# Value sums over eight key tiles instead of four, scores in three PSUM banks, and single products alternating with single scores

## The diff under test

Groups of eight, three score banks, halves in turn.

The value sums run over eight key tiles of the same chunk, issued right after the eighth tile's score and split in two times four, each behind the exponentials it reads. The scores go through banks 4, 5 and 7; bank 7 is shared with projections, maximum rows and transposes, which move to the ends of the eight-tile groups. Maxima are computed and reduced in halves of 512 columns, each followed by one score. The normalised chunk is transposed one chunk later (j - 2) except at the end. ScalarE's copies and normalisations move accordingly.

```diff
-WARM = 4
+OCT = 8
-NQ = NT // WARM
-PS_SLOTS = 8
+NQ = NT // OCT
+PS_SLOTS = OCT
+RING = (4, 5, 7)
-        MP = sb("MP", [P, FIRST, QT])
+        MP = sb("MP", [P, FIRST, 2 * QT])
...
-            return (4, 5, 0, 1)[t % 4] if isinstance(j, int) and j == NCH - 1 else 4 + t % 2
+            return (4, 5, 0, 1)[t % 4] if isinstance(j, int) and j == NCH - 1 else RING[t % OCT % 3]
...
+            def attend(b, j, with_out, with_turned):
+                last = isinstance(j, int) and j == NCH - 1
                 for t in range(NT):
-                    if t % WARM == 0:
-                        act.wait_ge(pv_done, b * (NCH * NQ) + j * NQ + (t // WARM + 1))
+                    if t % OCT == 0:
+                        act.wait_ge(pv_done, b * (NCH * NQ) + j * NQ + (t // OCT + 2))
                     act.wait_ge(s2_done, b * (NCH * NT) + j * NT + (t + 1))
                     nc.scalar.activation(PE_[:, t % PS_SLOTS, :], PS[:, score_bank(j, t), :], ACT.Exp).then_inc(exp_done, 1)
+                    if with_out and t == 1:
+                        copy_sums(b, j - 1)
+                    if with_turned:
+                        if t == (3 if last else 3 * OCT - 1):
+                            if not last:
+                                act.wait_ge(xnt_done, b * (2 * NCH) + j * 2 - 1)
+                                maximum_row(j + 1, PS[HC:HC + 1, 7, :])
+                            copy_xnt(b, j - 2, 0)
+                        if t == (OCT - 1 if last else NT - 1):
+                            copy_xnt(b, j - 2, 1)
...
                     if with_out:
-                        if t in (19, 21, 23, 25):
-                            normalise(b, j - 1, (t - 19) // 2)
+                        if t == (3 * OCT - 1 if last else NT - 1):
+                            for u in range(TC):
+                                normalise(b, j - 1, u)
+                    if last and t in (NT - 5, NT - 1):
+                        copy_xnt(b, j - 1, 0 if t == NT - 5 else 1)
...
+            def take_half(b, unit, h, tile, quarter, bank):
+                dve.wait_ge(s1_done, b * HALVES + unit * 2 + (h + 1))
+                nc.vector.tensor_reduce(MP[:, tile, 2 * quarter + h:2 * quarter + h + 1], PS[:, bank + h, :],
+                                        AX.X, ALU.max).then_inc(max_done, 1)
...
+                maxima(0, 4)
+                if with_out:
+                    add_layer0(b, j - 1, 0)
+                    token_statistics(b, j - 1, 0)
+                maxima(4, 8)
+                if units:
+                    join_max(b, j + 1, j * (4 * QT) + (AHEAD + 2 * QT))
...
+                if with_out:
+                    add_layer0(b, j - 1, 1)
+                    token_statistics(b, j - 1, 1)
+                maxima(8, 4 * QT)
...
+            def sums(b, j, q):
...
+                for g in range(OCT):
+                    t = OCT * q + g
+                    e = g % 4
+                    if e == 0:
+                        pe.wait_ge(exp_done, b * (NCH * NT) + j * NT + (t + 4 + 2))
+                    ins = nc.tensor.matmul(PS[e * G:(e + 1) * G, 6, :], V[:, t, :], PE_[:, t % PS_SLOTS, :],
+                                           start=(q == 0 and g < 4), stop=(q == NQ - 1 and g >= 4))
                 ins.then_inc(pv_done, 1)
...
+                for p in range(NT // 2):
+                    for h in range(2):
+                        half(p, h)
+                        scores(2 * p + h)
+                    if last:
+                        if p in (1, 3):
+                            transpose_xn(b, j - 2, p // 2)
+                        if p in (4, 6):
+                            output_projection(b, j - 1, p // 2 - 2, j * 2 - 2)
+                        if p in (13, 15):
+                            transpose_xn(b, j - 1, (p - 13) // 2)
+                    if p % 4 == 3:
+                        q = p // 4
+                        if not last:
+                            if (with_out and q < 2) or q == 2 or with_turned:
+                                pe.wait_ge(exp_done, b * (NCH * NT) + j * NT + (OCT * q + OCT))
                                 carry(pe)
+                            if with_out and q < 2:
+                                output_projection(b, j - 1, q, None)
...
+                        sums(b, j, q)
```

More of the change, by code:

```diff
@@ L33 @@
 AHEAD = FIRST * QT
-PAIRS = NT * QT
+HALVES = NT * QT * 2
 N_STEPS = 18
@@ L266, in first_window @@
             def first_window(b):
-                sp.wait_ge(s1_done, b * PAIRS + AHEAD)
+                sp.wait_ge(s1_done, b * HALVES + 2 * AHEAD)
                 for t in range(FIRST, FIRST + 4):
@@ L279, in attend @@
                 for k in range(tiles):
[L280 removed]
+                    sp.wait_ge(s1_done, b * HALVES + j * (8 * QT) + 2 * (AHEAD + (k + 1) * QT))
                     load_query(j * 4 + (FIRST + 4 + k), (FIRST + k) % 4)
@@ L441, in turn, with maximum_row @@
                             copy_xnt(b, NCH - 1, c - 5)
[L443 to L454, removed]
+            def maximum_row(j, source):
+                nc.scalar.activation(QA[0:1, bass.ds(j * CH, CH)], source, ACT.Copy).then_inc(qm_ready, 1)
@@ L473, in attention @@
-            def attention(b):
-                maximum_row(b, 0)
-                attend(b, 0, True, False)
-                with act.Fori(1, NCH - 1) as j:
+                    if with_out and t == 1:
[8 more added lines that the diff above has]
+                            copy_xnt(b, j - 2, 1)
+                    elif t == 3 * OCT - 1:
+                        act.wait_ge(mrow_done, b * 3 + j + 2)
+                        maximum_row(j + 1, PS[0:1, 7, :])
@@ new lines, in attend @@
+                    if with_out:
+                        if t == (3 * OCT - 1 if last else NT - 1):
[3 more added lines that the diff above has]
+                        copy_xnt(b, j - 1, 0 if t == NT - 5 else 1)
+            def attention(b):
+                act.wait_ge(mrow_done, b * 3 + 1)
+                maximum_row(0, PS[0:1, 7, :])
+                attend(b, 0, False, False)
+                attend(b, 1, True, False)
+                with act.Fori(2, NCH - 1) as j:
@@ L477, in attention @@
                     attend(b, j, True, True)
-                attend(b, NCH - 1, False, True)
+                attend(b, NCH - 1, True, True)
             def hidden_chunk(b, c, s):
@@ L563, in take_max @@
             def take_max(b, unit, tile, quarter, bank):
-                dve.wait_ge(s1_done, b * PAIRS + unit + 1)
+                dve.wait_ge(s1_done, b * HALVES + 2 * unit + 2)
                 if isinstance(quarter, int):
-                    where = MP[:, tile, quarter:quarter + 1]
+                    where = MP[:, tile, 2 * quarter:2 * quarter + 2]
                 else:
-                    where = MP[:, tile, bass.ds(quarter, 1)]
-                nc.vector.tensor_reduce(where, PS[:, bank:bank + 2, :], AX.XY, ALU.max).then_inc(max_done, 1)
+                    where = MP[:, tile, bass.ds(quarter * 2, 2)]
+                nc.vector.tensor_reduce(where, PS[:, bank:bank + 2, :], AX.X, ALU.max).then_inc(max_done, 2)
+            def take_half(b, unit, h, tile, quarter, bank):
+                dve.wait_ge(s1_done, b * HALVES + unit * 2 + (h + 1))
+                nc.vector.tensor_reduce(MP[:, tile, 2 * quarter + h:2 * quarter + h + 1], PS[:, bank + h, :],
+                                        AX.X, ALU.max).then_inc(max_done, 1)
             def join_max(b, j, units):
-                dve.wait_ge(max_done, b * PAIRS + units + 2)
+                dve.wait_ge(max_done, b * HALVES + units * 2 + 4)
                 nc.vector.tensor_reduce(XN[:, :, 0, HC], MP[:, 0:TC, :], AX.X, ALU.max, negate=True).then_inc(nm_ready, 1)
@@ L608, in attend, with maxima @@
             def attend(b, j, units, with_out):
[L610 to L625, removed]
+                def maxima(first, last):
+                    for u in range(first, min(last, units)):
+                        for h in range(2):
+                            take_half(b, j * (4 * QT) + (AHEAD + u), h, (u // QT + FIRST) % 4, u % QT, 2 * (u % 2))
+                maxima(0, 4)
[5 more added lines that the diff above has]
+                    join_max(b, j + 1, j * (4 * QT) + (AHEAD + 2 * QT))
+                    dve.wait_ge(nm_ready, b * NCH + j + 2)
+                if with_out:
+                    add_layer0(b, j - 1, 1)
+                    token_statistics(b, j - 1, 1)
+                maxima(8, 4 * QT)
             def attention(b):
@@ L855, in scores_for_max @@
             def scores_for_max(b, unit, slot, quarter, bank, free):
-                pe.wait_ge(max_done, b * PAIRS + unit + free)
+                pe.wait_ge(max_done, b * HALVES + 2 * (unit + free))
                 for h in range(2):
@@ L864, in scores_for_max, with scores_half @@
                     ins = nc.tensor.matmul(PS[:, bank + h, :], QC[:, slot * P:(slot + 1) * P], keys, start=True, stop=True)
```

(106 more changed lines are left out.)

12 lines of the change are left out of this document (1 added, 11 removed).

## The program it belongs to

```python
q = jnp.einsum('bhwc,cd->bhwd', tensor, w_q).reshape(b, L, DQK)
k = jnp.einsum('bhwc,cd->bhwd', tensor, w_k).reshape(b, L, DQK)
v = jnp.einsum('bhwc,cd->bhwd', tensor, w_v).reshape(b, L, DV)
scores = jnp.einsum('bqd,bkd->bqk', q, k)
beta = jax.nn.softmax(scores, axis=-1)
attn = jnp.einsum('bqk,bkd->bqd', beta, v).reshape(b, h, w, DV)
out = gamma * jnp.einsum('bhwd,dc->bhwc', attn, w_o)
return out + tensor
# then layer 1: x + sel, where sel is, in the chosen order of tokens,
# fc2(gelu(conv3(fc1(layernorm(x)))))
```

## Where the time went without the edit

| What | Value |
|---|---|
| Median of three runs | 2709.18 us (2708.84 to 2715.67) |
| The profiled execution's own time | 2723.49 us |
| Its span | 2720.6 us |
| TensorE (PE) busy | 2620.9 us, 96% |
| ScalarE (ACT) busy | 1951.7 us, 72% |
| VectorE (DVE) busy | 1879.8 us, 69% |
| Mean granted TensorE clock | 0.981 of full speed |
| Share of TensorE in the chain that ended last | 84% |

### One profiled run, no edit

How to read it: one execution, slowest core, us unless ns; L and a number is a source line. 1 busy time by engine, 2 the same in 40 slices (tenths; PEclk the granted TensorE clock), 3 DMA queues, 4 the chain that set the end, 5 groups by cost and what they waited for, 6 DMA issues and landing times.

```text
span 2720.6 us, 44533 instructions
## 1 busy us (share of the span) xinstructions
PE 2620.9 (96%) x12668; PEld 1472.3 (54%) x12668; DVE 1879.8 (69%) x2957; ACT 1951.7 (72%) x3323; POOL 405.1 (15%) x1356
## 2 busy tenths in 40 slices
PE   6999999999999999999999999999999999999978
PEld 3455465545755456554565545655466554655536
DVE  4786487865877567784777837787377783787725
ACT  3578766787578875778767777678866778667756
POOL 0012100221012210112001220022200212002220
PEclk9899999999999999999999999999999999999989
DMA  3000301003100121001210012100211002110001
GB/s 102 23 21 22 90 30 41 28 15 90 50 27 22 31 78 46 28 21 30 79 52 22 27 41 66 49 27 20 67 46 44 27 19 80 39 46 20 23 6 47
DMA packets 140931, 111.93 MB, mean 41 GB/s; under 512 B 9547, under 2 KB 135467, under 8 KB 140811
## 3 DMA queue, kind: packets, MB, share of 16 engines
q1 hardware_dynamic: 140810, 110.35, 14.2%
HBM read 51.60 MB, written 25.17 MB: 28 GB/s over the span
## 4 chain that ended last, share of the span: by engine, by line
PE 84%; ACT 8%; issue 3%; DVE 2%; POOL 1%; DMA 1%; SPq 1%; POOLq 0%; ACTq 0%; DVEq 0%; PEldq 0%
PE PS L954 21%; PE PS L918 18%; PE PS L864 17%; PE PS L1100 9%; PE PS L1064 9%; PE PS L889 3%; PE PS L904 3%; PE PS L841 3%; ACT PE_ L460 2%; PE PS L831 2%; ACT T L494 1%; POOL TMP L335 1%; ACT T L500 1%; ACT XN L422 1%; DVE MP L570 1%
## 5 line engine op out<-in xcount | busy, mean ns | idle before, releaser
L570 DVE TENSOR_REDUCE MP<-PS 128x1 f32<-128x1024 f32 (+1 forms) x1024 | 1218.7, 1217 | 368.0 <-PE PS L864 366.9
L460 ACT ACTIVATE PE_<-PS 128x512 f32<-128x512 f32 x2048 | 1108.5, 596 | 358.6 <-PE PS L954 351.1
L954 PE MATMUL PS<-QA,KA 128*128 (+1 forms) x2048 | 737.4, 440 | 22.5 <-ACT PE_ L460 21.8
L864 PE MATMUL PS<-KA,QC 128*128 128x512 f32 (+1 forms) x2048 | 665.9, 430 | 3.0 <-DVE MP L570 2.0
L954 PEld LDWEIGHTS PS<-QA,KA 128*128 128x128 f32 x2048 | 349.9, 190 | 569.1 <-ACT PE_ L460 480.4
L918 PE MATMUL PS<-PE_,V 128*32 128x512 f32 x4096 | 552.6, 612 | 0.0
L864 PEld LDWEIGHTS PS<-KA,QC 128*128 128x128 f32 x2048 | 378.2, 192 | 112.5 <-issue 30.6
L1064 PE MATMUL PS<-XNT,W 96*128 96x512 f32 (+1 forms) x768 | 344.7, 599 | 2.5 <-issue 1.9
L335 POOL TENSOR_TENSOR TMP<-ST 128x4 f32<-128x4 f32 x192 | 35.9, 203 | 1862.8 <-DVE ST L604 1862.8
L1100 PE MATMUL PS<-W,T 128*128 128x192 f32 x1536 | 271.7, 328 | 16.3 <-ACT T L500 12.1
L1100 PEld LDWEIGHTS PS<-W,T 128*128 128x128 f32 x1536 | 251.8, 190 | 40.1 <-ACT T L500 26.2
(11 more groups left out here) (87 smaller groups left out, 1660.0 us busy)
## 6 DMA issues: line engine op xcount, KB each, us to landing
XL<-in_x SPq DMA_DIRECT2D x64, 384.0 KB, 3.7
XR<-in_x SPq DMA_DIRECT2D x64, 384.0 KB, 3.4
out_x<-X SPq DMA_DIRECT2D x64, 384.0 KB, 2.6
QC<-QA SPq DMA_DIRECT2D x208, 64.0 KB, 1.8
QA<-QA SPq DMA_DIRECT2D x64, 128.0 KB, 2.4
KA<-KA SPq DMA_DIRECT2D x64, 128.0 KB, 2.4
QC<-QA SPq DMA_DIRECT2D x8, 384.0 KB, 3.6
W<-in_fc SPq DMA_DIRECT2D x2, 288.0 KB
```

The source lines that it names most:

```text
L460: nc.scalar.activation(PE_[:, t % PS_SLOTS, :], PS[:, score_bank(j, t), :], ACT.Exp).then_inc(exp_done, 1)
L570: nc.vector.tensor_reduce(where, PS[:, bank:bank + 2, :], AX.XY, ALU.max).then_inc(max_done, 1)
L864: ins = nc.tensor.matmul(PS[:, bank + h, :], QC[:, slot * P:(slot + 1) * P], keys, start=True, stop=True)
L954: nc.tensor.matmul(PS[:, score_bank(j, t), :], KA[:, t * P:(t + 1) * P], QA[:, bass.ds(j * CH, CH)], start=True, stop=True).then_inc(s2_do ...
```

## On the chip

New time over old: 0.9961, so close to no change.

The changed kernel takes 2701.45 us (median of 11 runs, 2700.29 to 2704.59) against 2712.28 us for the kernel before (11 runs, 2708.51 to 2715.67): a ratio of 0.9961, 95% interval 0.9952 to 0.9971, faster by 0.4%. The prediction was 2729 us. The profiled execution has a span of 2699.7 us at a mean granted TensorE clock of 0.991, against 2720.6 us at 0.981. The pair of profiles thus shows 21 us where the medians show 11.

What follows compares the result with a forecast made beforehand. TensorE sets the pace, partly by waiting; after the change each group is a serial chain. Per image +0.5, -1.5 and -2.3 sum to 3.3 lost, less slack 2.5; times eight 20 us: 2729 us, range 2665 to 2785.

Steps and rivals of the forecast that it cites:

- A loss of 17 to 20 us: Whole kernel: some 2.5 us lost per image, times eight images 20 us; slower by over 0.3% given chance 0.57.
- the loss of 2.3 us in the last chunk: Last chunk of each image, which has no maxima: about 25 us after the change against 22.7 before.
- four serial chains of 5.8 plus inserted copies: Last chunk: four groups of eight tiles, one after another at 5.8 us each, with inserted copies about 25 us.
- The first chunk: First chunk of each image: claimed to gain 0.5 us.
- The chain of a group: Group of eight: maximum product 0.26, score to exponential 0.53, exponentials 4.19, last four sums 1.00; about 6.1 us with hand-overs.
- Groups with an insertion: Groups with projections and transposes before the sums: 4.1 + 0.6 + 2.0 = 6.7 us, as much as before.
- The five chunks from the second to the sixth: Middle chunks of each image: about 0.3 us lost in each, 1.5 us in the five.
- The seventh: Seventh chunk of each image: claimed to change by under 0.2 us.
- The copy of the sums: ScalarE's copy of the value sums: claimed to delay exponentials by 0.5 us.
- The four normalisations: ScalarE's normalisations: claimed to delay the exponentials of the next chunk by 0.3 us.
- close to TensorE's pace: VectorE's maxima: two halves about 1.3 us against 1217 ns for 1024 columns, some 2 us more per chunk.
- The strongest other way: Three banks, half the switches: TensorE-paced groups of 5.8 us instead of 6.2, some 60 us back, 2665 us; faster 0.33.

## Review

### Why the prediction was wrong

Main cause of the measured outcome: two stretches at half TensorE clock per image are gone. Before the change TensorE waited in the first chunk of an image (0.81 and 0.20 us, for exponentials) and in the last (0.43 for an exponential and 1.44 us for the normalised tokens), and behind each of the two the granted clock fell from 2.4 to 1.2 GHz for some 3.4 us, in 15 of the 16 first and last chunks of the profiled execution. Filling just these waits of the old kernel with ten spare products gave 2700.06 us, against 2701.45 for the change and 2711 to 2712 for the old kernel. At full clock old and new order take the same time: attention of an image 209.2 and 209.3 us.

The Trainium skill, in TensorE: Matmul & The Clock Gate, section Terms, puts the cost of such throttling at the throttled time times the share of pulses withheld. For 3.4 us at half clock this is an estimate of 1.7 us. The trace comes close: one such stretch that happened in the seventh chunk of one image of the changed kernel made it 27.97 us instead of 26.34, 1.63 us more, and the fill took away 1.54 and 1.47 us. Where part of the slow stretch falls into a wait it costs less than that: with a wait of 3.26 us put into the last chunk of the changed kernel, 6.8 us at half clock came, of which 1.2 lay in the wait, and cost some 2.3 us.

Point by point:

- The direction. A loss of 17 to 20 us was forecast and a gain of 11 us measured. The range, 2665 to 2785 us, held the time. The forecast had no term for the clock. It was read from stretches of which one, the old last chunk, ran in part at half clock, and it gave the change nothing for ending that.
- The step that failed: the loss of 2.3 us in the last chunk, from "four serial chains of 5.8 plus inserted copies give about 25" set against 22.7 us for the old chunk. The 22.7 us (275.79 to 298.51) start behind the fourth exponential, while four chains cover the whole chunk. From the first exponential (273.87) to the final copy the old chunk took 24.64 us and the new one 23.87. So 1.9 us of the forecast loss come from a stretch that was cut too short, and the new chunk came out 1.1 below 25: its chain took 5.67 us and not 5.8, and the four normalisations fell wholly into ScalarE's wait. Of the old 24.64 us, some 1.5 were the half clock's. Counted in the second image from the first exponential to the end of the last, the last chunk went from 23.36 to 22.69 us, a gain of 0.67, made of 0.80 lost against the old order at full clock (21.89) and 1.47 won from the clock.
- The first chunk, forecast to gain 0.5 us, gained 2.38: 1.54 from the clock, 0.84 from the order (24.95 to 24.11).
- The chain of a group, forecast at 6.1 us for eight tiles, was right in kind and a little long: groups without an insertion take 5.90 us. With pairs of products instead of single ones they took 6.13, by just the 0.23 us of the product that then comes ahead of the first score, and the kernel 48 us more. Eight exponentials take 4.03 us there, not the 4.19 taken from the old trace.
- Groups with an insertion, forecast at 6.7 us, took 6.80 in the middle chunk that was read. The five chunks from the second to the sixth, forecast to lose 1.5 us together, lost 0.46 (135.72 to 136.18). The seventh, forecast to change by under 0.2 us, gained 0.33.
- The copy of the sums was said to delay exponentials by 0.5 us. It does: the eight exponentials it stands among take 4.51 us instead of 4.03. The four normalisations were said to delay the next chunk by 0.3 us. They don't: with three of the four left out the kernel took 2700.51 us, unchanged.
- VectorE was called close to TensorE's pace, with 1.3 us for two halves. They cost it 1.22 us, against 1.19 for the whole before, and in the middle chunks it still waits 0.3 to 1.8 us for products ahead of three groups in four.
- The strongest other way, groups of 5.8 us in which TensorE sets the pace, did not come. Its gain of 60 us was also less than its own figures give (0.4 us in 28 groups of an image, times eight images, are 90). The third bank keeps the group from growing: with two score banks the kernel took 2807.57 us. But the groups need it only to stand level with the old order.

What stays open: how much waiting brings the half clock. In the first chunk the changed kernel still waits 0.81 us for an exponential (second image) and keeps full clock; the old one waited 0.81 and 0.20 and did not. In the last chunk it waits four times, 0.28 to 0.47 us each, and keeps full clock too. And the old kernel's runs differ among themselves, 2705.51 us at a mean clock of 0.989 to 2721.61 at 0.982, so its waits bring the half clock in some executions more often than in others. The profiled one, at 2723.49 us, is among the slowest; at 1.5 us a stretch the 11 us of the medians are, by an estimate, seven or eight stretches and not fifteen, but no execution of that kind was profiled. Nor was it tried what the fourth to sixth chunks lose their 0.4 us to; by the rows it lies with the insertions.

### What to carry to other kernels

Before costing a change by an old stretch, read the granted clock of that stretch; where it falls to half, look for TensorE's waits ahead of it, and count them twice, once for themselves and once for what runs slowly behind them. Take the old and the new time of a stretch between the same two events: here a whole chunk was added up and set against a distance of rows that began after its fourth exponential. If the time of a kernel scatters with its mean clock, a few spare products in such a wait are the cheapest first trial, and they tell whether a larger change is worth its trouble. When a producer's buffers are refilled only after a whole group is consumed, the group costs first input to last output in series, and each instruction placed ahead of the first input is paid in full.

### What the runs showed of the hardware

In the last chunk of every image, a wait of 3.26 us put back into TensorE's work brought 6.8 us of half clock (3.4 in two of eight images). In the first image that cost some 2.3 us on top of the wait, and a last chunk of 22.7 us became one of 28.4. Waits far shorter did it too, 0.43 and 1.44 us within 3 us, while three waits of 0.46 us, 3.1 us apart, in the seventh chunk of the old kernel did not. The mean of 0.981 over a whole span looked harmless, and yet the hundredth between it and 0.991 was worth more than the reordering of 2048 score tiles. VectorE's row of 682 ns for a maximum over 512 columns is not its price: eight of them in a row take 4.87 us, 0.61 each. The first product behind a group of sums in four column groups starts the next row 0.33 us later (172.00 to 172.33) where products otherwise stand 0.23 us apart. TensorEngine Tiling (Array Packing) in the Trainium skill, section Key Properties, says that changing the tiling mode drains the engine. The 0.1 us is no proof of it, as a score behind a mere wait stands 0.34 us from the next row as well (178.05 to 178.39 with two score banks); no run here isolates such a drain.
